# A cumulative-difference product as two fp32r passes, with its operand split on GpSimd

## The chip, the cores and the metric

One Trainium2 chip, all 8 cores. Each core runs the same program on its own inputs: four cores share one of two sequences, and each of the four repeats the first two layers of its sequence and then keeps its own 256 tokens. The metric is the device time of the slowest core, in microseconds (us).

## The reference, cut to what matters

Four blocks follow one another, each with a residual and a layer norm: two layers of a Mamba-2 state space model, a ternary feed-forward block, an RWKV-like attention, and a routed mixture of experts. The change lies in the Mamba layers. In the reference they are a scan over tokens:

```python
def step(state, inputs):
    dA_t, dt_t, x_t, B_t, C_t = inputs          # dA = exp(dt * A)
    state = dA_t[:, :, None, None] * state + (dt_t[:, :, None] * x_t)[..., None] * B_t[:, None, None, :]
    y_t = jnp.einsum('bhpn,bn->bhp', state, C_t)
    return (state, y_t)
```

## The kernel before, in words

The 1024 tokens of a sequence go through each of the two Mamba layers in two tiles of 512 (n = 0 to 3 over both layers), and each tile in four chunks of 128 tokens (g = 0 to 15 over both layers). Inside a chunk the scan is done as matrix products. The decay between token s and token t of a chunk is the exponential of a sum of the steps `a = dt * A` from s+1 to t. It is computed for all pairs and all four heads at once:

- `steps(g)`, on GpSimd (L310), multiplies the chunk's 128 x 4 values of `a`, spread over 128 columns, with a triangular mask `tri`. The result `st` is 128 x 512.
- `differences(g)`, on TensorE (L585), multiplies the other triangular mask, `low`, with `st`. The sum over the partitions lands in the PSUM bank `p_diff`.
- `between(g)`, on ScalarE (L1142), takes the exponential: `L`.
- `masked(g)`, on GpSimd (L336), multiplies `L` with the products of the chunk's B and C rows (`gm`, L1562 on VectorE), giving `mt`.
- `chunk_back(g)`, on TensorE (L608 to L619), forms the chunk's output and its addition to the state. VectorE's own `chunk_back(g)` adds it to the faded state (L1588), and GpSimd's `fade(g)` (L354) fades the state for the next chunk. GpSimd's `decayed(g)` (L345) prepares the operand of the addition to the state.

`st`, `L` and `mt` are rings of two buffers. `p_diff` is one bank: `differences(g)` waits until `between(g-1)` has read it, and `steps(g)` until `differences(g-2)` is done. Around this stand the projections of the next tile (L551, L562, L578), the causal convolutions on VectorE (L1552, nine for each tile), the gated norm on ScalarE, and the output projection (L637). GpSimd's other work in this stretch is `carried_taps` (five tiny products, L322 to L329), `diagonal` and `gated_wout` (L410, L417, four products of 128 x 128 each), `add_input` (L362), and for the feed-forward block `ffn_input` (L369) and `hidden_squares`.

Every engine runs its calls in an order that is written out by hand, one list of calls for each engine, and waits on semaphores where it needs another engine's result. So a call that waits holds up all calls behind it on its engine. `stay_warm` is a product of constants that nobody reads, put where TensorE would otherwise stand still.

The feed-forward block already has products in fp32r (L670, L671): an operand is split into a part that fp32r holds exactly and a remainder, and two passes are added up in PSUM. All other products named here are in fp32.

Of the kernel before, what the change touches and what calls it, by code (L numbers as in the profile page):

```python
# [75 lines left out]
def program(nc, d):  # L76
    with ExitStack() as ctx:
# [11 lines left out]
        def sems(names):  # L89
# [69 lines left out]
        st, L, mt = ring("st", 2, [P, NH, Q]), ring("L", 2, [P, NH, Q]), ring("mt", 2, [P, NH, Q])  # L159
# [71 lines left out]
        (st_ready, diff_full, L_ready, gt_full, gm_ready, gt_free, mt_ready, y_full, ds_full, faded_ready, state_ready,  # L231
         yo_ready, yt_ready, yg_ready, ss_ready, turn_full, yT_ready, o_full, lss_ready, r2_ready, h_ready, hx_ready) = sems(
            "st diff_f L gt_f gm gt_free mt y_f ds_f faded state yo yt yg ss turn_f yT o_f lss r2 h hx")
# [68 lines left out]
        def _(pool):  # L302
            v = nc.gpsimd

            def steps(g):

                n, c = divmod(g, NC)
                at(pool, a_ready, n + 1)
                at(pool, diff_full, g - 1)
                v.tensor_tensor(st[g % 2][:, :, :], a[n % 2][:, c, :].unsqueeze(2).broadcast_to([P, NH, Q]),  # L310
                                tri.unsqueeze(1).broadcast_to([P, NH, Q]), ALU.mult).then_inc(st_ready, 1)
# [118 lines left out]
            gated_wout(1)  # L430
            steps(2)
            diagonal(1)
            steps(3)
            masked(0)
            decayed(0)
            decayed(1)
            masked(1)
            fade(1)
            fade(2)
            decayed(2)  # L440
            masked(2)
            steps(4)
            steps(5)
            masked(3)
            fade(3)
            decayed(3)
            decayed(4)
            masked(4)
            steps(6)
            steps(7)  # L450
            decayed(5)
            fade(4)
            fade(5)
            masked(5)
            fade(6)
            masked(6)
            decayed(6)
            steps(8)
            carried_taps(1)
            fade(7)  # L460
            masked(7)
            decayed(7)
            steps(9)
            steps(10)
            add_input(0)
            masked(8)
            decayed(8)
            decayed(9)
            masked(9)
            fade(9)  # L470
            decayed(10)
            steps(11)
            masked(10)
            add_input(1)
            fade(10)
            masked(11)
            decayed(11)
            steps(12)
            fade(11)
# [3 lines left out]
            decayed(12)  # L483
            fade(12)
            masked(13)
            decayed(13)
            fade(13)
# [3 lines left out]
            ffn_input(0)  # L491
            decayed(15)
            fade(14)
            hidden_squares(0, 0)
            hidden_squares(0, 1)
            hidden_sum(0)
            fade(15)
            masked(15)
            make_late()
            ffn_input(1)  # L500
# [12 lines left out]
            join_own(4)  # L513
            weigh_values(5)
            weigh_values(6)
            join_own(5)
            weigh_values(7)
# [6 lines left out]
        def _(pe):  # L524
# [296 lines left out]
            stay_warm(p_out)  # L821
            stay_warm(p_out)
            stay_warm(p_out)
# [3 lines left out]
            project_x(0, 2)  # L827
            project_x(0, 0)
            stay_warm(p_out)
            stay_warm(p_out)  # L830
            stay_warm(p_out)
            differences(0)
            project_x(0, 1)
            differences(1)
            sums(0)
# [10 lines left out]
            project_x(1, 0)  # L846
            project_x(1, 1)
            chunk_front(1)
# [4 lines left out]
            chunk_back(1)  # L853
            chunk_front(3)
            project_out(0)
            differences(3)
            turn_y(1)
            project_x(1, 2)
            project_out(1)
            chunk_back(2)  # L860
            project_z(1, 0)
            project_z(1, 1)
            chunk_back(3)
            turn_y(2)
            chunk_front(4)
# [1356 lines left out]
```

## Time and profile before

| | |
|---|---|
| median of the runs shown | 210.33 us |
| lowest of the runs shown | 209.91 us |
| the profiled execution's own time | 209.48 us |
| its span, first to last instruction, slowest core | 206.9 us |
| spans of the eight cores | 204.4 to 206.9 us |
| busy: TensorE, VectorE, ScalarE, GpSimd | 189.9, 163.6, 123.0, 101.6 us |

The span is what the trace covers; the profiled execution's own time is 2.6 us longer. The two Mamba layers reach from about 12 us to about 118 us of the span, the feed-forward block overlaps them at the end, attention lies between about 118 us and 187 us, and the experts come last. The names of the engines in the rows are PE (TensorE matmuls), PEld (TensorE weight loads), DVE (VectorE), ACT (ScalarE), POOL (GpSimd).

### The profile page before, as it was taken

How to read it: one execution, taken by the hardware profiler on the slowest of the kernel's cores; microseconds unless marked ns; L12 is line 12 of the kernel's file. 1: busy time of each engine (PE TensorE's matmuls, PEld its weight loads, DVE VectorE, ACT ScalarE, POOL GpSimd, SP SyncE). 2: the span in 40 equal slices, each digit the busy share in tenths (PEclk: the TensorE clock that was granted, in tenths of full speed). 3: DMA queues.
4: the chain of work that ended last, by engine and by line, in shares of the span. 5: the costliest groups of instructions: out<-in, count | busy, mean ns of one | idle time of the engine just before them, and what ended most of it. 6: DMA issues, size and time to landing. Idle time of an engine off the chain costs nothing.

```text
span 206.9 us, 3827 instructions; the slowest of 8 cores (204.4 to 206.9 us)
## 1 busy us (share of the span) xinstructions
PE 189.9 (92%) x1148; PEld 151.3 (73%) x1148; DVE 163.6 (79%) x449; ACT 123.0 (59%) x306; POOL 101.6 (49%) x130
## 2 busy tenths in 40 slices
PE   7799999999999899999999889999999987787990
PEld 3457797887689678787789657976688786686880
DVE  6289299879899886977957871967689999984983
ACT  2269848862779747996556447534766438824430
POOL 0079649276477787509994036400275973520000
PEclk9999999999999999999999999969999999999999
DMA  5999900000000000000000000000000000000000
GB/s 130 303 313 272 337 26 2 2 3 0 2 3 0 0 0 3 3 0 0 3 0 0 5 0 2 0 0 3 2 0 0 3 0 2 3 0 0 0 0 25
DMA packets 3706, 7.49 MB, mean 36 GB/s; under 512 B 1507, under 2 KB 1763, under 8 KB 3559
## 3 DMA queue, kind: packets, MB, share of 16 engines
q1 hardware_dynamic: 3687, 7.26, 11.5%
q8 instruction: 9, 0.15, 0.3%
q14 instruction: 10, 0.08, 0.1%
HBM read 7.12 MB, written 0.13 MB: 35 GB/s over the span
## 4 chain that ended last, share of the span: by engine, by line
PE 53%; DVE 20%; issue 11%; ACT 10%; DMA 3%; POOL 1%; SPq 1%; DVEq 0%; ACTq 0%
DVE acc L1552 4%; PE p_y L615 4%; PE turn L723 3%; PE p_diff L585 3%; DMA row<-in_row 3%; PE turn L562 3%; PE p_out L637 2%; DVE run L1778 2%; PE p_ds L619 2%; PE p_diff L780 2%; PE p_y L610 2%; PE turn L736 2%; PE p_ds L813 2%; PE turn L680 2%; PE p_y L608 2%
## 5 line engine op out<-in xcount | busy, mean ns | idle before, releaser
L1552 DVE SCALAR_TENSOR_TENSOR acc<-turn,par,acc 128x511 f32<-128x511 f32 (+2 forms) x36 | 25.6, 741 | 2.1 <-ACT acc L1129 1.9
L336 POOL TENSOR_TENSOR mt<-gm,L 128x512 f32<-128x512 f32 x16 | 20.7, 1296 | 12.1 <-ACT decay L1137 6.3
L310 POOL TENSOR_TENSOR st<-a,cst 128x512 f32<-128x512 f32 x16 | 16.5, 1040 | 13.2 <-DVE a L1536 12.5
L397 POOL TENSOR_TENSOR w<-w,val 128x512 f32<-128x512 f32 x8 | 11.1, 1389 | 23.2 <-DVE w L1766 23.2
L1167 ACT ACT_TABLE_LOAD x14 | 18.0, 1283 | 0.2
L585 PE MATMUL p_diff<-st,cst 128*128 128x512 f32 x32 | 16.5, 597 | 0.0
L615 PE MATMUL p_y<-xdt,mt 128*128 128x64 f32 x128 | 16.1, 269 | 0.0
L615 PEld LDWEIGHTS p_y<-xdt,mt 128*128 128x128 f32 x128 | 15.6, 192 | 0.0
L403 POOL TENSOR_TENSOR w<-run,w 128x512 f32<-128x512 f32 x8 | 12.5, 1572 | 5.2 <-DVE run L1778 5.2
L1778 DVE TENSOR_TENSOR_SCAN run<-keep,w 128x514 f32<-128x514 f32 x8 | 13.7, 1727 | 0.0
L345 POOL TENSOR_TENSOR xdec<-xdt,decay 128x256 f32<-128x256 f32 x16 | 10.1, 630 | 7.2 <-ACT L L1142 5.3
L354 POOL TENSOR_TENSOR faded<-state,decay 128x256 f32<-128x256 f32 x14 | 9.0, 645 | 8.7 <-DVE state L1588 8.7
L637 PEld LDWEIGHTS p_out<-wout,yT 128*128 128x128 f32 x64 | 8.9, 191 | 4.5 <-ACT yT L1189 2.9
L562 PE MATMUL turn<-u,win 128*128 128x512 f32 x24 | 11.7, 595 | 0.0
L1142 ACT ACTIVATE L<-p_diff 128x512 f32<-128x512 f32 x16 | 9.4, 589 | 3.0 <-PE p_diff L585 2.0
L723 PE MATMUL turn<-watt,mix_k 128*128 128x512 f32 x18 | 10.2, 650 | 0.8 <-ACT ew L1246 0.8
L736 PE MATMUL turn<-vt,ew 128*128 128x129 f32 x72 | 10.0, 280 | 0.6 <-DVE ew L1726 0.6
L637 PE MATMUL p_out<-wout,yT 128*128 128x128 f32 x64 | 10.1, 280 | 0.5 <-ACT yT L1189 0.5
L619 PE MATMUL p_ds<-xdec,btok 128*128 128x256 f32 x32 | 10.4, 407 | 0.0
L736 PEld LDWEIGHTS turn<-vt,ew 128*128 128x128 f32 x72 | 9.2, 196 | 1.6 <-issue 1.4
L1129 ACT ACTIVATE acc<-turn,par 128x512 f32<-128x512 f32 x12 | 9.3, 771 | 1.4 <-PE turn L562 1.4
L610 PEld LDWEIGHTS p_y<-diag,xs 128*128 128x128 f32 x64 | 9.5, 191 | 0.7
(288 smaller groups left out, 546.3 us busy)
## 6 DMA issues: line engine op xcount, KB each, us to landing
watt<-in_watt SPq DMA_DIRECT2D x1, 1536.0 KB
win<-in_win SPq DMA_DIRECT2D x2, 322.0 KB, 6.3
x<-in_x SPq DMA_DIRECT2D x2, 256.0 KB, 4.3
wvn<-in_wvn SPq DMA_DIRECT2D x1, 512.0 KB
wo<-in_wo SPq DMA_DIRECT2D x1, 512.0 KB
gproj<-in_gproj SPq DMA_DIRECT2D x1, 512.0 KB
uproj<-in_uproj SPq DMA_DIRECT2D x1, 512.0 KB
dproj<-in_dproj SPq DMA_DIRECT2D x1, 512.0 KB
```

The lines of the kernel that those rows point to most:

```text
L310: v.tensor_tensor(st[g % 2][:, :, :], a[n % 2][:, c, :].unsqueeze(2).broadcast_to([P, NH, Q]), tri.unsqueeze(1).broadcast_to([P, NH, Q]), ...
L336: v.tensor_tensor(mt[g % 2][:, :, :], gm[g % 2][:, :].unsqueeze(1).broadcast_to([P, NH, Q]), L[g % 2][:, :, :], ALU.mult).then_inc(mt_read ...
L562: mm(turns[XBANK[i]][:, :], win[:, n // NT, lo:lo + P], u[:, :], start=True, stop=True).then_inc(x_full[i], 1)
L585: mm(p_diff[:, :, :], low, st[g % 2][:, :, :], start=True, stop=True).then_inc(diff_full, 1)
L615: last = mm(p_y[:, 0, h, :], mt[b][:, h, :], xdt[b][:, h, :], start=False, stop=True, skip_group_check=True)
L619: mm(p_ds, btok[b][:, :], xdec[b][:, :, :], start=True, stop=True).then_inc(ds_full, 1)
L637: last = mm(p_o, yT[g % 2][:, i, :], wout[:, g // NK, i, :], start=(i == 0), stop=(i == 1))
L723: mm(p_keys[i][h], mix_k[:, k], watt[:, 0, n], start=True, stop=False)
L736: last = mm(m_at(f_), ew[i % 2][:, f_ * P:(f_ + 1) * P], vt[:, i, :], start=(i == 0 and f_ % FPB == 0), stop=(i == NPREV - 1), skip_group_ ...
L1167: act.preload_act_table_set(name + "_and_others")
L1552: v.scalar_tensor_tensor(acc[:, j, late:], turns[XBANK[i]][:, 0:TT - late], par[:, l, w:w + 1], acc[:, j, late:], ALU.mult, ALU.add).then_ ...
L1778: v.tensor_tensor_scan(flat(run[f_]), flat(keep), w4[f_][:, 0:2, :].rearrange("p a t -> p (a t)"), 0.0, ALU.mult, ALU.add)\
```

## The change

`st` becomes two tiles in fp32r, `st_hi` and `st_lo`. For each tile of 512 tokens, a new function `split_steps(n)` on GpSimd copies the 128 x 16 values of `a` to fp32r (`a_hi`) and subtracts (`a_lo`). `steps(g)` then makes two masked products instead of one. `differences(g)` makes two fp32r products, added up in `p_diff`, instead of one fp32 product; its mask is copied once to fp32r (`low_r`). All four engines' lists of calls are in a new order; each list holds the same calls as before, with the four calls of `split_steps` added, and the same number of `stay_warm` (56).

```diff
-        st, L, mt = ring("st", 2, [P, NH, Q]), ring("L", 2, [P, NH, Q]), ring("mt", 2, [P, NH, Q])
+        st_hi, st_lo = ring("st_hi", 2, [P, NH, Q], F32R), ring("st_lo", 2, [P, NH, Q], F32R)
+        a_hi, a_lo, low_r = ring("a_hi", 2, [P, NC, NH], F32R), ring("a_lo", 2, [P, NC, NH], F32R), sb("low_r", [P, P], F32R)
+        L, mt = ring("L", 2, [P, NH, Q]), ring("mt", 2, [P, NH, Q])
...
+            def split_steps(n):
+
+                at(pool, a_ready, n + 1)
+                at(pool, st_ready, 2 * NC * (n - 1))
+                v.tensor_copy(a_hi[n % 2][:, :, :], a[n % 2][:, :, :]).then_inc(split_step, 1)
+                pool.wait_ge(split_step, 2 * n + 1)
+                v.tensor_tensor(a_lo[n % 2][:, :, :], a[n % 2][:, :, :], a_hi[n % 2][:, :, :].bitcast(F32), ALU.subtract).then_inc(split_step, 1)
+
             def steps(g):
 
                 n, c = divmod(g, NC)
-                at(pool, a_ready, n + 1)
+                at(pool, split_step, 2 * (n + 1))
                 at(pool, diff_full, g - 1)
-                v.tensor_tensor(st[g % 2][:, :, :], a[n % 2][:, c, :].unsqueeze(2).broadcast_to([P, NH, Q]),
-                                tri.unsqueeze(1).broadcast_to([P, NH, Q]), ALU.mult).then_inc(st_ready, 1)
+                for part, out in ((a_hi, st_hi), (a_lo, st_lo)):
+                    v.tensor_tensor(out[g % 2][:, :, :], part[n % 2][:, c, :].bitcast(F32).unsqueeze(2).broadcast_to([P, NH, Q]),
+                                    tri.unsqueeze(1).broadcast_to([P, NH, Q]), ALU.mult).then_inc(st_ready, 1)
...
+            pool.wait_ge(s_cst, 16)
+            v.tensor_copy(low_r[:, :], low).then_inc(low_set, 1)
+            diagonal(0)
+            split_steps(0)
             steps(0)
             steps(1)
-            diagonal(0)
+            steps(2)
+            steps(3)
             gated_wout(0)
-            carried_taps(0)
             gated_wout(1)
...
             def differences(g):
 
-                at(pe, st_ready, g + 1)
+                if g == 0:
+                    pe.wait_ge(low_set, 1)
                 at(pe, L_ready, g)
-                mm(p_diff[:, :, :], low, st[g % 2][:, :, :], start=True, stop=True).then_inc(diff_full, 1)
+                at(pe, st_ready, 2 * g + 1)
+                mm(p_diff[:, :, :], low_r[:, :], st_hi[g % 2][:, :, :], start=True, stop=False)
+                at(pe, st_ready, 2 * g + 2)
+                mm(p_diff[:, :, :], low_r[:, :], st_lo[g % 2][:, :, :], start=False, stop=True).then_inc(diff_full, 1)
```

GpSimd's list of calls in the Mamba layers is then, in full:

```
diagonal(0) split_steps(0) steps(0) steps(1) steps(2) steps(3) gated_wout(0) gated_wout(1)
decayed(0) masked(0) masked(1) decayed(1) diagonal(1) fade(1) carried_taps(0) masked(2) fade(2)
decayed(2) split_steps(1) decayed(3) steps(4) masked(3) fade(3) steps(5) steps(6) decayed(4)
masked(4) fade(4) steps(7) decayed(5) add_input(0) masked(5) masked(6) fade(5) decayed(6) fade(6)
split_steps(2) steps(8) masked(7) decayed(7) steps(9) fade(7) steps(10) masked(8) decayed(8)
masked(9) decayed(9) fade(9) add_input(1) steps(11) decayed(10) masked(10) fade(10)
carried_taps(1) fade(11) masked(11) decayed(11) split_steps(3) steps(12) steps(13) steps(14)
masked(12) decayed(12) decayed(13) fade(12) masked(13) steps(15) masked(14) decayed(14) fade(13)
hidden_squares(0, 0) hidden_squares(0, 1) decayed(15) fade(14) hidden_sum(0) ffn_input(0)
masked(15) fade(15)
```

Near the end of attention, VectorE's `clip_own(7)` moves from behind `den_own(3)` to behind `den_own(1)`, and GpSimd's `weigh_values(7)` from behind `join_own(5)` to ahead of it. The other moves in the lists shift calls by a few places.

## Rows read from the trace of the kernel before

**Rows 1.** The page: busy time by engine, and the chain's shares by engine.

```profile
PE 189.9 (92%) x1148; PEld 151.3 (73%) x1148; DVE 163.6 (79%) x449; ACT 123.0 (59%) x306; POOL 101.6 (49%) x130
...
PE 53%; DVE 20%; issue 11%; ACT 10%; DMA 3%; POOL 1%; SPq 1%; DVEq 0%; ACTq 0%
```

**Rows 2.** Windows, core 0: busy us (count) of PE, PEld, DVE, ACT, POOL; PE clock; DMA.

```profile
21.00:116.00 95.00, 93.61 (x602) 76.77 (x600) 79.53 (x234) 65.18 (x159) 61.15 (x73) 1.00 0.06 20
133.00:140.00 7.00, 7.00 (x34) 5.31 (x35) 4.55 (x22) 2.23 (x8) 0.00 (x0) 0.76 0.00 0
```

**Rows 3.** Timeline of TensorE: start, us, line; an fp32 difference and its follower.

```profile
76.65 1.02 PE L585 MATMUL p_diff<-st,cst 128*128 128x512 f32 x2
77.52 0.61 PE L637 MATMUL p_out<-wout,yT 128*128 128x128 f32 x4
```

**Rows 4.** Timeline of TensorE: the fp32r products of the feed-forward block.

```profile
103.56 0.40 PE L670 MATMUL turn<-xf_hi,up_t 128*128 128x512 f32 x1
103.80 0.40 PE L671 MATMUL turn<-xf_lo,up_t 128*128 128x512 f32 x1
104.03 0.38 PE L628 MATMUL p_out<-cst,yg 128*128 128x128 f32 x2
```

**Rows 5.** The chain in order of time: first and last of its eight differences.

```profile
20.94 0.87 PE p_diff L585 x2
...
101.27 0.87 PE p_diff L585 x2
```

**Rows 6.** Groups by line and form, TensorE: busy us, mean ns.

```profile
L585 PE MATMUL p_diff<-st,cst 128*128 128x512 f32 x32 | 16.5, 597 | 0.0
...
L724 PE MATMUL turn<-dkr,ages_r 66*128 66x512 f32 x9 | 7.8, 865 | 0.0
```

**Rows 7.** Groups by line and form, GpSimd: busy us, mean ns, idle before.

```profile
L336 POOL TENSOR_TENSOR mt<-gm,L 128x512 f32<-128x512 f32 x16 | 20.7, 1296 | 12.1 <-ACT decay L1137 6.3 <-issue 3.0 <-DVE gm L1562 2.9
L310 POOL TENSOR_TENSOR st<-a,cst 128x512 f32<-128x512 f32 x16 | 16.5, 1040 | 13.2 <-DVE a L1536 12.5 <-PE p_diff L585 0.8
L403 POOL TENSOR_TENSOR w<-run,w 128x512 f32<-128x512 f32 x8 | 12.5, 1572 | 5.2 <-DVE run L1778 5.2
...
L410 POOL TENSOR_SCALAR diag<-cst,par 128x128 f32<-128x128 f32 x4 | 2.4, 603 | 0.0
...
L322 POOL TENSOR_TENSOR carry<-hist,par 128x9 f32<-128x9 f32 x2 | 0.4, 203 | 0.0
```

**Rows 8.** Timeline of GpSimd: its first products, and where it stood idle.

```profile
11.85 2.04 POOL L310 TENSOR_TENSOR st<-a,cst 128x512 f32<-128x512 f32 x2 [10.92 <-DVE a L1536]
...
20.68 1.04 POOL L310 TENSOR_TENSOR st<-a,cst 128x512 f32<-128x512 f32 x1
23.25 1.26 POOL L336 TENSOR_TENSOR mt<-gm,L 128x512 f32<-128x512 f32 x1 [1.53 <-DVE gm L1562]
...
42.79 0.61 POOL L345 TENSOR_TENSOR xdec<-xdt,decay 128x256 f32<-128x256 f32 x1 [5.25 <-ACT L L1142]
...
92.72 1.27 POOL L336 TENSOR_TENSOR mt<-gm,L 128x512 f32<-128x512 f32 x1 [6.25 <-ACT decay L1137]
```

**Rows 9.** Single lines of VectorE: duration ns, least, median and most.

```profile
L1519 DVE TENSOR_SCALAR xn<-h,mv,rs x8: 338/342/651, 46.6 to 75.4; 128x128 f32<-128x128 f32 x8
...
L1679 DVE TENSOR_TENSOR hsq<-hid x4: 953/1085/1752, 107.8 to 130.3; 128x512 f32<-128x512 f32 x4
```

**Rows 10.** Timeline of VectorE near the end of attention.

```profile
174.56 1.67 DVE L1786 SCALAR_TENSOR_TENSOR er<-w,prev,er 128x256 f32<-128x256 f32 x4
176.14 0.42 DVE L1766 TENSOR_SCALAR w<-w 128x512 f32<-128x512 f32 x1
```

**Rows 11.** Timeline of GpSimd: its last value product.

```profile
176.65 1.36 POOL L397 TENSOR_TENSOR w<-w,val 128x512 f32<-128x512 f32 x1 [4.04 <-DVE w L1766]
```

**Rows 12.** Cores: span, mean granted TensorE clock.

```profile
core 0: 206.9 us, clock 0.991
...
core 3: 205.0 us, clock 0.999
```

More of the change, by code:

```diff
@@ L423, in _ @@
             v.memset(X2T[:, T + 1:], 0.0).then_inc(zeros_set, 1)
+            pool.wait_ge(s_cst, 16)
+            v.tensor_copy(low_r[:, :], low).then_inc(low_set, 1)
+            diagonal(0)
+            split_steps(0)
             steps(0)
             steps(1)
-            diagonal(0)
+            steps(2)
+            steps(3)
             gated_wout(0)
-            carried_taps(0)
[L430 to L438, printed above, removed]
+            gated_wout(1)
+            decayed(0)
+            masked(0)
+            masked(1)
+            decayed(1)
+            diagonal(1)
+            fade(1)
+            carried_taps(0)
+            masked(2)
             fade(2)
             decayed(2)
-            masked(2)
+            split_steps(1)
+            decayed(3)
             steps(4)
-            steps(5)
             masked(3)
             fade(3)
-            decayed(3)
+            steps(5)
+            steps(6)
             decayed(4)
             masked(4)
-            steps(6)
+            fade(4)
             steps(7)
             decayed(5)
-            fade(4)
+            add_input(0)
+            masked(5)
+            masked(6)
             fade(5)
-            masked(5)
+            decayed(6)
             fade(6)
-            masked(6)
-            decayed(6)
+            split_steps(2)
             steps(8)
-            carried_taps(1)
-            fade(7)
             masked(7)
@@ L463, in _ @@
             steps(9)
+            fade(7)
             steps(10)
-            add_input(0)
             masked(8)
             decayed(8)
+            masked(9)
             decayed(9)
-            masked(9)
             fade(9)
+            add_input(1)
+            steps(11)
             decayed(10)
-            steps(11)
             masked(10)
-            add_input(1)
             fade(10)
+            carried_taps(1)
+            fade(11)
             masked(11)
             decayed(11)
+            split_steps(3)
             steps(12)
-            fade(11)
             steps(13)
@@ L483, in _ @@
             decayed(12)
+            decayed(13)
             fade(12)
             masked(13)
-            decayed(13)
-            fade(13)
             steps(15)
@@ L1027, in _ @@
             stay_warm(turns[1])
+            att_start()
+            stay_warm(turns[1])
+            stay_warm(turns[1])
+            stay_warm(turns[1])
+            stay_warm(turns[1])
+            stay_warm(turns[1])
+            stay_warm(turns[1])
+            att_out(0)
+            stay_warm(turns[1])
+            att_out(1)
+            stay_warm(turns[1])
+            stay_warm(turns[1])
+            stay_warm(turns[1])
+            stay_warm(turns[1])
+            stay_warm(turns[1])
+            stay_warm(turns[1])
+            stay_warm(turns[1])
+            att_out(2)
+            att_out(3)
+            att_out(4)
+            att_out(5)
+            att_out(6)
+            att_out(7)
             stay_warm(turns[1])
@@ L1414, in _ @@
             tables("natural_log_exp")
+            squares(12)
+            squares(13)
+            gated_rstd(12)
+            between(15)
+            age_rows()
+            hidden_root(0)
             take_y(13)
```

402 lines of the change are left out of this document (187 added, 215 removed).

## The prediction, made before the change ran

> **What bounds the kernel now.** I read the page first, for busy time by engine and for the chain that ended last: TensorE is busy 92% of the span and holds 53% of the chain, VectorE 79% and 20%; GpSimd is busy 49% and holds 1% of the chain [rows 1]. That is an average over stages, so the second view is the windows. I cut the stretch in which the changed work lies, 21 to 116 us, where both Mamba layers run at steady pace: TensorE is busy 93.61 of 95 us at the full clock, VectorE 79.53, GpSimd 61.15 [rows 2]. The third view is TensorE's timeline in that stretch, where a busy share can be checked: if each group starts when the one before it has used up its own columns, the engine works and doesn't wait. The difference at 76.65 lasts 1.02 us as a record, but the next product starts 0.87 us after it [rows 3], and the whole stretch looks like that. The end of a record overlaps with its follower, so the price of a product is the distance between starts and not its duration. TensorE's queue is thus the bound of this stretch, with VectorE behind it (79.53/95 = 84%).
>
> The chain says the same with a reservation: of the 16 differences it holds eight, the first at 20.94 and the last at 101.27 [rows 5]. Between them it runs over VectorE and ScalarE for some stretches (convolutions, table loads, norms), chiefly where a new tile is brought in. There TensorE is full as well, but something else is as late.
>
> **The change, part by part.**
>
> *Two fp32r passes instead of one fp32 product.* The price of the fp32 product is 0.87 us [rows 3]. The fp32r product of the same size (128 x 512) stands in the feed-forward block: two passes start at 103.56 and 103.80, and the next product at 104.03 [rows 4]. A pair of passes costs 0.47 us, and each difference saves 0.40. Differences 0 and 1 lie before 21 us, where TensorE fills its time with `stay_warm`; they give nothing. The other 14 give 14 x 0.40 = 5.6 us, if TensorE stays the bound throughout. The lower end is the eight on the chain: 8 x 0.40 = 3.2 us. The upper end is all 16: 6.4 us. I take 5.6, because TensorE is full in the whole stretch.
>
> *Second masked product.* Each `steps` gets a second product of 128 x 512. The form of the first, with both inputs spread out, takes 1.04 us [rows 7]. That an fp32r result takes as long no row shows; the bounds are 1.04 and the slowest GpSimd product of that size, 1.57 (L403), whose inputs are both full tiles. I take 1.04, the row of the same inputs. Twelve calls (4 to 15) fall into the stretch: 12 x 1.04 = 12.5 us.
>
> *Splitting.* `split_steps` is two products of 128 x 16 with a wait between. The nearest row is `carried_taps` with 128 x 9: 0.20 us [rows 7]; with the wait some 0.45 us, and three calls in the stretch make 1.4 us. For `low_r`, a copy of 128 x 128, the nearest row is `diagonal` at 0.60 us [rows 7]; it stands, with `diagonal(0)`, in the 10.92 us in which GpSimd waits for the first `a` [rows 8] and costs nothing.
>
> *The start.* GpSimd gets `a` at 11.85 [rows 8]. The new list has split 0 (0.45) and steps 0 to 3 (8 x 1.04 = 8.3), so until 20.6; both `gated_wout` (4 x 0.60 = 2.4) until 23.0; then `decayed(0)`. The first `masked` began at 23.25, after 1.53 us of idle for `gm` [rows 8]; now it begins at about 23.6, with `decayed(0)` already done, which before came behind it. The first difference ends some 0.6 us later (0.45 + 1.04 for its second part, less what TensorE saves and begins early), hidden as `L(0)` isn't used before `masked(0)`. I count nothing. `diagonal(1)` (1.2) and `carried_taps(0)` (5 x 0.20 = 1.0) move into the stretch; what waits for them, the second layer's diagonal product and the second tile's last taps, comes later.
>
> *GpSimd's load.* 61.15 [rows 2] + 12.5 + 1.4 + 1.2 + 1.0 + 1.9 (the part of `gated_wout` after 21) - 0.7 (the part of `steps(3)` that lay there) = 78.5 us, in a stretch of 95 - 5.6 = 89.4: 88%. It was 64%. Behind `steps` in its queue stand `masked`, `decayed` and `fade`, for which TensorE and VectorE wait. Their cover is GpSimd's idle time: 5.25 us before 42.79 and 6.25 us before 92.72 alone [rows 8], and in the new list `steps(4)`, and `steps(12)` and `steps(13)`, stand in these gaps. So I count no direct stall.
>
> *VectorE beside a busier GpSimd.* VectorE instructions with all their operands in SBUF don't keep their duration here: the norm's products take 342 ns as a rule and once 651, the squares 953 at best and 1752 at worst [rows 9]. I put the excess down to GpSimd, which was at work beside them; busy for more of the time, it will meet them more often. Between nothing and 5.9 us (19 such VectorE instructions in the stretch, 8 norms, 4 of the feed-forward norm, 2 squares and their sum, 4 ternary, each delayed by 651 - 342 = 0.31), I take one more of the size of the worst square, 1752 - 953 = 0.8 us.
>
> *The new order elsewhere.* It holds the same calls. Near the end of attention, GpSimd's last value product starts at 176.65, after 4.04 us of idle [rows 11], released by a clip at 176.14 that stood behind four products of 0.42 us [rows 10]. The clip now stands behind two, so both can start 0.8 us earlier, and the chain behind it (join, scan, join) with it. As other work may come between, I take half: 0.4 us. The other moves I count as nothing, with 1 us to either side.
>
> *The clock.* Core 0 falls to the lower level for a part of 133 to 140 us (mean 0.76 of full speed, so half of the time at 1.2 GHz) with TensorE busy throughout [rows 2]. Its span is 206.9 us against 205.0 on core 3, whose clock stayed up [rows 12]. Should the new order avoid that, up to 1.9 us are to be won; I count none, as the same calls stand ahead of that place.
>
> **Sum.** -5.6 + 0.8 - 0.4 = -5.2 us. The profiled execution took 209.48, so 204.3. The runs shown stand at 209.91 and 210.33 (one far off left aside); the middle of the three is 209.91, 0.43 above the profiled one, so I predict 204.7 us, 2.5% less. A change of about 2%, 4.2 us, is what measuring this kernel can tell from none: faster means under 205.7, slower over 214.1.
>
> **The rivals.**
>
> *Only the chain's differences count.* Where a tile is brought in, VectorE's convolutions and ScalarE's tables are as late as TensorE, and what TensorE saves there becomes idle time. For it: only eight on the chain [rows 5]. Against it: TensorE was full there too, so calls that it holds can move up. -3.2 + 0.8 - 0.4 = -2.8: 207.1 us.
>
> *VectorE is held up by GpSimd.* The row that speaks for it is the norm's 651 ns against 342 [rows 9]. If half of the 19 instructions get such a delay on the path, that is 2.9 us instead of 0.8: 206.8 us. The Trainium skill, "Advanced Engine Details and Errata", Mode Summary, has the rule for it: the second port of VectorE is shared with GpSimd, and two-port VectorE instructions and GpSimd's block each other; rows 9 agree as far as they go.
>
> *GpSimd becomes the bound.* The place is its queue between `steps` and the `fade` and `decayed` behind it: the state of chunk g+1 needs `fade`, `decayed` delays the addition, and TensorE waits for both. If each second product and split is paid in full, that is 12.5 + 1.4 - 5.6 = 8.3 us on top: 209.48 + 8.3 + 0.43 = 218.2 us. It decides once GpSimd has no idle time left: 89.4 - 78.5 = 10.9 us over 24 products, 0.45 us each, so at 1.49 us per product. L403 at 1.57 lies beyond, L310 at 1.04 well below [rows 7]. Against it is also the 1% that GpSimd has of the chain; for it, that a queue that is 88% full and works in strict order will be late at times.
>
> *The passes aren't shorter.* The fp32r product of the keys (L724) has a mean of 0.87 us per record [rows 6]. If each pass of the differences took half of the fp32 product, TensorE would save nothing: 0.8 - 0.4 = +0.4, 210.3 us. Against it is the distance of starts [rows 4]; a record of L724 begins while the product before it still runs.
>
> **How the numbers follow.** The forecast 0.57, with 200.8 to 206.5 as its own range: the low end has 16 differences (6.4), no hindrance, 0.8 from the end of attention and 1.9 from the clock (209.9 - 9.1); the high end has 1 us lost to the order and another 0.8 to VectorE. Of it 0.51 lie under 205.7. Only the chain's differences 0.15, VectorE held up 0.07, passes not shorter 0.06, GpSimd as the bound 0.15. Faster 0.51; same 0.06 + 0.15 + 0.07 + 0.06 = 0.34; slower 0.15. The range for 8 in 10 is 200.8 to 211.0: it takes in the first four cases with 0.7 us to spare and leaves out GpSimd as the bound.
>
> **What would show it.** In the changed trace, two records of the differences should be followed by the next product 0.47 us after the first's start; TensorE should still be busy over 95% in the Mamba layers; `chunk_back(15)`'s products should come about 5 us earlier in the span; the masked products should last 1.04 us. If GpSimd is the bound, `fade` and `decayed` start with no idle before them, TensorE shows waits for GpSimd at L608, L615 and L619, and GpSimd's share of the chain rises from 1% to over 10%. If only the chain's differences count, TensorE's idle time in the stretch rises by over 2 us, released by VectorE and ScalarE. The prediction is wrong above all if masked products in fp32r are slow, or if the new order elsewhere moves more than 1 us.

## The result, and the profile after

| | before | after |
|---|---|---|
| median of the runs | 210.23 us | 216.26 us |
| the profiled execution's own time | 209.48 us | 216.38 us |
| spans of the eight cores | 204.4 to 206.9 us | 209.8 to 214.4 us |
| mean granted clock of the cores | 0.989 to 1.000 | 0.960 to 0.984 |

The changed kernel takes 1.0276 times as long, with a 95% interval of 1.0246 to 1.0305. Ratios here and below leave out runs that a lower clock on some cores made slower throughout. The forecast was 204.7 us and its range ended at 211.0, so it was wrong in sign.

The page of the slowest core (core 3), against [rows 1]: TensorE is busy for about as long, but the span is longer. GpSimd is busy 21 us more, and VectorE 5. In the chain TensorE gives share to VectorE, and GpSimd rises from 1% to 4%. The line in the middle is the granted clock in 40 slices: three stretches aren't at the full clock.

```profile
PE 191.6 (89%) x1148; PEld 154.8 (72%) x1148; DVE 168.5 (79%) x449; ACT 124.5 (58%) x306; POOL 122.7 (57%) x155
...
PEclk9959999999699999999999999999999999979999
...
PE 46%; DVE 26%; ACT 10%; issue 10%; POOL 4%; DMA 3%; SPq 1%; DVEq 0%; ACTq 0%; POOLq 0%
```

The windows of core 0, with the columns of [rows 2] (the clock is the third number from the end). The steady stretch of the Mamba layers begins some 4 us later than before and ends later still, so the first window is cut from 25 us.

```profile
25.00:120.00 95.00, 88.23 (x572) 73.93 (x571) 81.49 (x219) 63.85 (x154) 74.76 (x96) 0.98 0.02 7
...
6.00:12.00 6.00, 3.90 (x19) 3.27 (x18) 1.19 (x6) 0.95 (x3) 1.19 (x2) 0.79 1.03 333
12.00:18.00 6.00, 6.00 (x20) 3.29 (x19) 3.74 (x14) 3.15 (x10) 4.45 (x6) 0.64 0.99 296
...
54.00:60.00 6.00, 5.74 (x24) 4.27 (x25) 4.66 (x12) 3.80 (x8) 2.54 (x4) 0.73 0.00 0
...
186.00:192.00 6.00, 5.45 (x30) 4.98 (x29) 6.00 (x12) 2.84 (x8) 1.69 (x2) 0.72 0.01 3
```

TensorE is busy 88 us of 95 instead of 93.6. What the passes save is there, as idle time.

**The passes.** TensorE's timeline on core 0: a difference and the product behind it. From the first pass to the next product it is 0.55 us (77.06 to 77.61), against 0.87 [rows 3] and the 0.47 of the feed-forward pair [rows 4].

```profile
77.06 0.48 PE L604 MATMUL p_diff<-st_hi,low_r 128*128 128x512 f32 x1
77.38 0.39 PE L606 MATMUL p_diff<-st_lo,low_r 128*128 128x512 f32 x1
77.61 0.28 PE L667 MATMUL turn<-asum,cst 128*128 128x2 f32 x2
```

**GpSimd's products.** Groups by form on core 0, against [rows 7]: busy us, mean ns. The masked products in fp32r take 1.04 to 1.07 us, the two parts of the splitting 0.20 and 0.22.

```profile
L347 POOL TENSOR_TENSOR mt<-gm,L 128x512 f32<-128x512 f32 x16 | 21.0, 1315 | 4.0 <-DVE gm L1583 2.7 <-issue 1.3
...
L321 POOL TENSOR_TENSOR st_hi<-a_hi,cst 128x512 fp32r<-128x512 f32 x16 | 17.1, 1067 | 1.5 <-PE p_diff L606 1.2
L321 POOL TENSOR_TENSOR st_lo<-a_lo,cst 128x512 fp32r<-128x512 f32 x16 | 16.6, 1039 | 0.0
...
L313 POOL TENSOR_TENSOR a_lo<-a,a_hi 128x16 fp32r<-128x16 f32 x4 | 0.9, 222 | 0.3
```

**The start.** First TensorE on core 0: one `stay_warm` (L801) stands behind the input transposes where there were four, TensorE is idle for 2.10 us until 9.55 (before, 1.34 us at this place), and six products of the input projections, 2.80 us on core 2 with its clock up, take 4.75. Then GpSimd on core 2: `decayed(0)` waits for `btok`, and `masked(0)`, which doesn't need it, waits behind it, until 24.84; e10 below shows how little hangs on that.

```profile
7.06 0.39 PE L801 MATMUL p_out<-cst 128*128 128x128 f32 x2
9.55 1.84 PE L568 MATMUL turn<-win,u 128*128 128x4 f32 x8 [2.10 <-ACT u L1131]
...
12.24 4.75 PE L579 MATMUL turn<-u,win 128*128 128x512 f32 x6
```

```profile
24.27 0.61 POOL L356 TENSOR_TENSOR xdec<-xdt,decay 128x256 f32<-128x256 f32 x1 [1.12 <-DVE btok L1588]
24.84 2.50 POOL L347 TENSOR_TENSOR mt<-gm,L 128x512 f32<-128x512 f32 x2
```

**The norm of the third tile**, on core 7. The rows are of GpSimd, VectorE and TensorE. They answer to [rows 9]: the four norm products take 3.52 us; before, the same four took 1.73 (the line at the end). TensorE's transposes show their rhythm: each of the last two waits 0.89 us, and they start 1.22 us apart, as long as a GpSimd product lasts.

```profile
48.15 1.04 POOL L321 TENSOR_TENSOR st_lo<-a_lo,cst 128x512 fp32r<-128x512 f32 x1
49.15 0.61 POOL L356 TENSOR_TENSOR xdec<-xdt,decay 128x256 f32<-128x256 f32 x1
49.72 1.26 POOL L373 TENSOR_TENSOR hx<-h,x 128x512 f32<-128x512 f32 x1
50.94 1.26 POOL L347 TENSOR_TENSOR mt<-gm,L 128x512 f32<-128x512 f32 x1
...
48.75 3.52 DVE L1540 TENSOR_SCALAR xn<-h,mv,rs 128x128 f32<-128x128 f32 x4 [0.60 <-ACT rs L1111]
52.20 0.28 DVE L1583 TENSOR_TENSOR gm<-p_gt,cst 128x128 f32<-128x128 f32 x1
...
49.89 0.33 PE L559 MATMUL turn<-cst,xn 128*128 128x128 f32 x1 [0.18 <-DVE xn L1540]
51.11 0.33 PE L559 MATMUL turn<-cst,xn 128*128 128x128 f32 x1 [0.89 <-DVE xn L1540]
52.33 0.33 PE L559 MATMUL turn<-cst,xn 128*128 128x128 f32 x1 [0.89 <-DVE xn L1540]
```

```profile
45.48 1.73 DVE L1519 TENSOR_SCALAR xn<-h,mv,rs 128x128 f32<-128x128 f32 x4
```

The spans, against [rows 12]: no core of any run of the changed kernel had a clock above 0.984.

```profile
core 0: 213.9 us, clock 0.960
...
core 7: 209.8 us, clock 0.984
```

### The profile page after: what moved, and what is told of

Same layout as the page of the kernel before. It is cut to its first block, busy times and chain, and to the rows that moved or that the text cites. A ratio compares the mean times of both kernels' runs of the same rounds, so it can differ in the third digit from the quotient of the medians.

```text
span 214.4 us, 3855 instructions; the slowest of 8 cores (209.8 to 214.4 us)
## 1 busy us (share of the span) xinstructions
PE 191.6 (89%) x1148; PEld 154.8 (72%) x1148; DVE 168.5 (79%) x449; ACT 124.5 (58%) x306; POOL 122.7 (57%) x155
## 4 chain that ended last, share of the span: by engine, by line
PE 46%; DVE 26%; ACT 10%; issue 10%; POOL 4%; DMA 3%; SPq 1%; DVEq 0%; ACTq 0%; POOLq 0%
PE turn L579 6%; DVE run L1799 4%; DVE acc L1573 3%; PE p_y L636 3%; DMA row<-in_row 3%; PE p_out L658 2%; DVE xn L1540 2%; PE p_ds L834 2%; PE p_ds L793 2%; PE turn L701 2%; PE turn L757 2%; PE turn L819 2%; DVE xf L1686 2%; PE p_ds L640 2%; DVE er L1807 2%
## 5 line engine op out<-in xcount | busy, mean ns | idle before, releaser
L1573 DVE SCALAR_TENSOR_TENSOR acc<-turn,par,acc 128x511 f32<-128x511 f32 (+2 forms) x36 | 26.3, 744 | 5.1 <-ACT acc L1150 4.7
L408 POOL TENSOR_TENSOR w<-w,val 128x512 f32<-128x512 f32 x8 | 12.4, 1556 | 21.1 <-DVE w L1787 21.1
L321 POOL TENSOR_TENSOR st_hi<-a_hi,cst 128x512 fp32r<-128x512 f32 x16 | 17.1, 1066 | 1.8 <-PE p_diff L606 1.6
L321 POOL TENSOR_TENSOR st_lo<-a_lo,cst 128x512 fp32r<-128x512 f32 x16 | 16.6, 1038 | 0.0
L579 PE MATMUL turn<-u,win 128*128 128x512 f32 x24 | 14.7, 733 | 0.4 <-ACT zs L1169 0.4
L1799 DVE TENSOR_TENSOR_SCAN run<-keep,w 128x514 f32<-128x514 f32 x8 | 12.7, 1599 | 0.0
L380 POOL TENSOR_SCALAR X<-s,fmv,frs 128x128 f32<-128x128 f32 x8 | 7.4, 931 | 8.3 <-ACT froot L1221 8.3
L793 PE MATMUL p_ds<-wo,w 128*128 128x128 f32 x32 | 6.4, 359 | 3.9 <-DVE w L1813 3.8
```

The lines of the kernel that those rows point to most:

```text
L321: v.tensor_tensor(out[g % 2][:, :, :], part[n % 2][:, c, :].bitcast(F32).unsqueeze(2).broadcast_to([P, NH, Q]), tri.unsqueeze(1).broadcast ...
L408: v.tensor_tensor(w[:, :, 0, :], w[:, :, 1, :], val[f_][:, :].unsqueeze(1).broadcast_to([P, 2, OWN]), ALU.mult)\
L579: mm(turns[XBANK[i]][:, :], win[:, n // NT, lo:lo + P], u[:, :], start=True, stop=True).then_inc(x_full[i], 1)
L1573: v.scalar_tensor_tensor(acc[:, j, late:], turns[XBANK[i]][:, 0:TT - late], par[:, l, w:w + 1], acc[:, j, late:], ALU.mult, ALU.add).then_ ...
L1799: v.tensor_tensor_scan(flat(run[f_]), flat(keep), w4[f_][:, 0:2, :].rearrange("p a t -> p (a t)"), 0.0, ALU.mult, ALU.add)\
```

## The experiments

Two measures stand beside the ratios. The first is the start of VectorE's gated product `yg` of a chunk, read from the timelines (median of eight cores, us): it shows where in the Mamba layers a kernel falls behind.

| `yg` of chunk | 0 | 1 | 4 | 5 | 8 | 12 | 15 |
|---|---|---|---|---|---|---|---|
| before | 26.5 | 30.7 | 49.6 | 54.3 | 70.7 | 96.5 | 116.4 |
| after | 30.5 | 35.6 | 55.8 | 61.9 | 76.2 | 102.8 | 123.4 |
| e4 old order, TensorE alone | 27.6 | 31.8 | 50.8 | 55.5 | 71.7 | 97.0 | 117.3 |
| e5 old order, GpSimd alone | 30.0 | 34.1 | 55.2 | 59.9 | 77.7 | 105.6 | 126.2 |
| e2 new order, old arithmetic | 30.6 | 35.8 | 55.1 | 60.9 | 75.8 | 102.8 | 123.0 |
| e3 fillers at the start | 28.2 | 33.3 | 53.5 | 59.2 | 73.4 | 100.1 | 120.6 |
| e7 GpSimd clear of the norms | 29.0 | 34.1 | 52.4 | 58.0 | 73.2 | 98.4 | 120.2 |
| e10 mended order | 28.2 | 33.0 | 51.3 | 56.9 | 72.1 | 97.3 | 118.6 |

The second is the span of a core at like clock, over all cores and runs of a kernel, against the kernel before on the same chip (number of cores in brackets). It separates, roughly, what the clock costs from what the order of work costs: inside the first column the clocks of before are still a little higher (0.985 in the mean on the chip of e7) than those of the changed kernel (0.979).

| kernel | clock 0.97 to 0.99 | clock 0.994 and more |
|---|---|---|
| before (chip of e7, e8) | 207.8 (66) | 205.3 (87) |
| after (another chip) | 211.6 (21) | none |
| e7 | 209.0 (40) | 206.0 (1) |
| e8 | 209.1 (24) | 206.3 (33) |
| before (chip of e10 to e12) | 207.8 (96) | 205.6 (84) |
| e10 mended order, full change | 208.6 (26) | 206.4 (54) |
| e11 mended order, old arithmetic | 208.8 (28) | 206.5 (65) |
| e12 mended order, TensorE alone | 204.9 (15) | 202.8 (24) |

### The parts alone: e1, e2, e4, e5

e1 has the old order with the whole arithmetic; e2 the new order with the old arithmetic; e4 the old order with one masked product in fp32r that both passes read (the remainder is left out, and the exponents come out doubled); e5 the old order with splitting and second product, which nobody reads, and the fp32 difference, which still waits for both products.

```diff
 e1, e5: GpSimd's old list, with
+            split_steps(n)                      # ahead of steps(4 * n)
 e4, e6, e12: steps(g) makes st_hi only, and
+                mm(p_diff[:, :, :], low_r[:, :], st_hi[g % 2][:, :, :], start=True, stop=False)
+                mm(p_diff[:, :, :], low_r[:, :], st_hi[g % 2][:, :, :], start=False, stop=True).then_inc(diff_full, 1)
```

> The calls in the order of the kernel before, with the new arithmetic: splits, two masked products and two fp32r passes; each split stands ahead of the first steps call of its tile. Theory A, the second masked products on GpSimd hold VectorE and the queue up: slower than before by 3 to 8 us, 213 to 218. Theory B, the new order is what costs: faster than before by 4 to 5 us, about 205.

> The new order of calls with the arithmetic of before: one masked product, one fp32 product, no splits. Theory A, GpSimd's second products: within 1 us of before, 209 to 211. Theory B, the new order: slower by 5 us or more, 215 or over. Theory C, only the fewer stay_warm calls at the start cost, by a lower TensorE clock there: slower by 2 to 3 us, 212 to 213, with the mean clock below 1.00 between 6 and 18 us on most cores.

> The order of before with TensorE's part of the change alone: one masked product, written in fp32r, and two fp32r passes that both read it, so the exponents come out doubled and the remainder is left out; no splits. If TensorE bounds the Mamba layers as the prediction said: 16 x 0.40 less 0.8 for the start, so 4 to 6 us faster, 204 to 206. If only the differences on the chain count: 2.5 to 3.5 us faster, about 207. If something else takes over at once: within 1 us of before.

> The order of before with GpSimd's part alone: splits, and the second masked product into a tile that nobody reads; TensorE keeps the fp32 product of the whole steps, and waits for both. Theory A: slower by 5 to 12 us, 215 to 222, with the norm's four products on VectorE several times their 1.1 to 1.7 us. If GpSimd's idle time covers the second products, as the prediction said: within 1 us of before.

Measured, as ratios to before: e2 1.0274 (1.0191 to 1.0356), e4 0.9914 (0.9866 to 0.9963), e5 1.0386 (1.0309 to 1.0464). e1 has no ratio; its median was 222.84 us against 211.99, and on the 15 cores with a clock of 0.994 or more its span was 215.3 us against 205.4 for before. By the same measure e5 stands at 214.6 us (19 cores). So in the old order the whole change costs some 10 us, and TensorE's saving takes nothing off GpSimd's price.

TensorE's saving alone is worth 0.9%, 1.8 us, by the ratio, but only 0.5 us at a clock of 0.994 or more (204.9 us on 37 cores, against 205.4 on 55), and in the chunks next to nothing: from `yg(0)` to `yg(15)` it is 89.7 us against 89.9. The window of core 0 in e4, a little later than in [rows 2], and the longest of TensorE's waits there (before, it waited 0.8 us for `h` and nowhere for `xs`):

```profile
22.00:117.00 95.00, 91.36 (x605) 77.07 (x604) 79.57 (x233) 65.61 (x160) 61.70 (x74) 1.00 0.06 21
```

```profile
PE p_out L634 <- DVE h L1612: 1.0, 3, 0.5
PE p_gt L600 <- ACT xs L1170: 0.5, 1, 0.5
```

TensorE became 2.25 us less busy and the layers no shorter: where it waits, it waits for VectorE and ScalarE, which were as late. GpSimd's work alone costs 3.9% in the old order. Of its 9.8 us at chunk 15, 3.5 are there at chunk 0, where GpSimd has no idle time from 11.20 to 29 us and `masked(0)` starts at 25.66. Over the other 6.3 us lie the norm's products at the new tiles, which grew by 3.8 us: they take 2.92 and 3.71 us instead of 1.73 and 1.11:

```profile
25.66 1.27 POOL L347 TENSOR_TENSOR mt<-gm,L 128x512 f32<-128x512 f32 x1
```

```profile
49.89 2.92 DVE L1534 TENSOR_SCALAR xn<-h,mv,rs 128x128 f32<-128x128 f32 x4
...
80.03 3.71 DVE L1534 TENSOR_SCALAR xn<-h,mv,rs 128x128 f32<-128x128 f32 x4 [0.60 <-ACT rs L1105]
```

The new order alone costs 2.7%, as much as the whole change, and falls behind at the same chunks: 4.1 us at chunk 0, and 2.4 more up to chunk 15 (92.3 us from `yg(0)` to `yg(15)` on every core, against 89.9). The fourth tile's norm products grow in it as in the changed kernel, where they take 3.19 us; the third tile's hardly do, without second products on GpSimd. Core 7:

```profile
50.74 1.82 DVE L1519 TENSOR_SCALAR xn<-h,mv,rs 128x128 f32<-128x128 f32 x4 [0.60 <-ACT rs L1090]
...
77.40 3.17 DVE L1519 TENSOR_SCALAR xn<-h,mv,rs 128x128 f32<-128x128 f32 x4
```

### The clock and the norms: e3, e6, e7, e8

```diff
 e3, e8: TensorE's list
             turn_in(0)
             stay_warm(p_out)
+            stay_warm(p_out)
+            stay_warm(p_out)
+            stay_warm(p_out)
             project_dt(0)
 e7, e8: GpSimd's list
             decayed(5)
-            add_input(0)
+            pool.wait_ge(xn_ready, 12)
             masked(5)
...
             fade(6)
+            add_input(0)
...
             fade(9)
-            add_input(1)
-            steps(11)
+            pool.wait_ge(xn_ready, 16)
             decayed(10)
             masked(10)
+            steps(11)
...
             decayed(11)
+            add_input(1)
 e8: 16 more stay_warm ahead of own_decay(7), att_out(0) and att_out(3)
```

> The changed kernel with four constant products instead of one behind the first input transposes, as before the change. Clock theory: seven of eight cores fell to the lower clock at 9 to 17 us because TensorE stood idle some 2.3 us there; with the fillers back the clock stays up at the start, the first chunks come about 2 us earlier, and the time is about 214 us against 216.3 (ratio to before 1.017). Rival (the start is late because of the order of calls, not of the clock): 1.025 to 1.03 as now.

> New order, one masked product in fp32r read by both passes; the split and the remainder's product are left out. If GpSimd's added work is what costs time inside the new order, this is 2 to 5 us faster than the changed kernel (ratio 1.005 to 1.018). If the order and the clock cost it by themselves, it stays at 1.02 to 1.03, like the new order with the old arithmetic (1.027).

> The changed kernel with GpSimd kept off its big products while VectorE makes the norm products of tiles 2 and 3: it waits for them ahead of its product for chunk 5 and ahead of chunk 10's calls, and the two additions of the input and the steps of chunk 11 move behind. Theory that VectorE's norm products wait for whole GpSimd products: the four norm products of tile 2 fall from 3.5 us to 2 or less, of tile 3 from 3.2 to 1.5 or less, TensorE's idle time there goes, and the time falls by 2 to 4 us (ratio 1.01 to 1.02). Rival (GpSimd's full queue is the bound, so what it waits it pays later): no gain, 1.025 to 1.035.

> The two edits together (fillers at the start, GpSimd clear of the norms), and 16 more constant products in TensorE's idle time at the end of attention. If clock and norms carry the loss, the granted clock comes back to 0.99 or more on most cores and the time is 210 to 212 us (ratio 1.000 to 1.01). If the order of calls itself costs the rest, it stays above 1.015.

e3 has no ratio: in three of its four runs (224.24 to 225.63 us) two or four cores had a mean clock under 0.86. The fourth took 215.75 us, 1.019 of the median of before, and its trace tells the mechanism. On all eight cores the clock is 1.00 from 6 to 18 us, and the chunks come 2.3 us earlier from the first on. TensorE was still idle 1.56 us there, against 2.10.

```profile
6.00:12.00 6.00, 4.44 (x29) 3.44 (x28) 1.42 (x8) 1.31 (x4) 1.28 (x3) 1.00 1.02 320
12.00:18.00 6.00, 5.77 (x34) 4.05 (x33) 5.89 (x16) 4.33 (x12) 5.78 (x8) 1.00 0.98 313
```

```profile
9.56 1.02 PE L568 MATMUL turn<-win,u 128*128 128x4 f32 x8 [1.56 <-ACT u L1134]
...
10.97 2.80 PE L579 MATMUL turn<-u,win 128*128 128x512 f32 x6
```

e7: 1.0110 (1.0055 to 1.0164) against 1.0276 for the changed kernel, each against before on its own chip: 1.7%, 3.5 us. Not all of that is GpSimd's waiting. The edit begins at chunk 5, but e7's traced run is 1.5 us ahead at chunk 0 already. At like clock the difference is 2.6 us (second table). From `yg(0)` to `yg(15)` the changed kernel takes 92.4 us on the three cores whose clock stayed up in the layers and 93.5 to 94.0 on the other five; e7 takes 90.2 us on four cores and 91.2 on the four whose clock fell there. The norm's products of the third tile fall from 3.52 to 1.62 us, those of the fourth from 3.19 to 1.11. On core 7 GpSimd stands idle 0.67 us for it, and TensorE's 0.89 us waits are gone:

```profile
49.16 1.62 DVE L1542 TENSOR_SCALAR xn<-h,mv,rs 128x128 f32<-128x128 f32 x4 [0.60 <-ACT rs L1113]
...
50.86 2.52 POOL L347 TENSOR_TENSOR mt<-gm,L 128x512 f32<-128x512 f32 x2 [0.67 <-DVE xn L1542]
...
50.32 0.84 PE L561 MATMUL turn<-cst,xn 128*128 128x128 f32 x3 [0.18 <-DVE xn L1542]
```

With these waits the second fall of the clock goes too: 1.00 from 50 to 62 us on all eight cores, against 0.86 on five of eight after the change. So it was the norm, through TensorE's idle time, that cost the clock there. On four of e7's cores a fall came near 103 us instead, where the changed kernel had none. That e7 waits and wins refutes the rival that GpSimd's queue was the bound at these places.

e8: 1.0067 (1.0024 to 1.0109). The clock is 1.00 from 184 to 198 us on all eight cores, against 0.88 on six of eight; at like clock it equals e7.

e6 (1.0065, 0.9998 to 1.0132) against after and e2: the middle values say that in this order TensorE's saving is worth 2.1% and GpSimd's added work costs 2.1%, but their intervals are wide; e10 to e12 ask again.

### Mending the rest: e9 to e12

e10 is e8 with `masked(0)` ahead of `decayed(0)`, two more fillers at the start and seven between 115 and 133 us. e11 and e12 have its order with the old arithmetic and with TensorE's part alone. e9 is the kernel before with seven fillers in that same stretch.

```diff
 e10, e11, e12: GpSimd's list
-            decayed(0)
             masked(0)
+            decayed(0)
             masked(1)
 e9: TensorE's list of before, e.g.
             keys(0, 0)
+            stay_warm(flat4(p_diff), G)
+            stay_warm(flat4(p_diff), G)
+            stay_warm(flat4(p_diff), G)
             keys(0, 1)
```

> The kernel before with 7 more constant products in TensorE's idle time between 115 and 133 us. Clock theory: the drop at 134 to 138 us, which the profile before shows on cores 0 and 2, follows idle TensorE time in that stretch; with the fillers it becomes rarer, the slowest core is 0.5 to 2 us faster (ratio 0.990 to 0.998). Rival (the drop doesn't hang on this idle time, or the fillers delay the work behind them): 1.000 or a little more.

> The changed kernel with all mends: GpSimd clear of the norms, masked(0) ahead of decayed(0) (it waited 1.5 us for an operand that only decayed(0) needs), six constant products at the start, 16 at the end of attention, 7 between 115 and 133 us. If those were the whole loss, the chunks come no later than before and the ratio to before is 0.985 to 1.000. If the order of calls keeps a cost of its own, 1.002 to 1.008.

> The same mended order with the old arithmetic (one masked product, one fp32 product). If TensorE's 0.40 us per difference count on the path in this order and GpSimd's second products are hidden, it is 2 to 5 us slower than the mended kernel with the new arithmetic. If the one pays for the other, it is within 1 us of it.

> The same mended order with one masked product in fp32r read by both passes; split and remainder's product are left out. What it gains over the mended kernel with the full arithmetic is the price of GpSimd's added work: 2 to 4 us if that still costs path time, under 0.5 us if it is hidden. What it gains over the mended order with the old arithmetic is what TensorE's saving is worth there: up to 5.6 us.

Measured: e9 0.9933 (0.9884 to 0.9982), e10 1.0012 (0.9970 to 1.0054), e11 1.0028 (0.9981 to 1.0075), e12 0.9828 (0.9765 to 0.9892). e9 is 0.7% faster than before: 51 of its 96 cores kept a clock of 0.994 or more, against 84 of 232 of before, at nearly the same span (205.8 and 205.6 us).

In the mended order the new arithmetic has no price and no gain (e10 against e11). The order itself keeps a small one: at like clock e10 and e11 take 0.8 to 1.0 us more than before (second table). The ratios hide it, because the clock stays up on more cores, 54 of 96 in e10; fillers do that for the kernel before too, as e9 shows. TensorE's part is worth 2.0% (e12 against e11), GpSimd's costs 1.8% (e12 against e10). The windows of core 0, e10 and then e11: TensorE 4.2 us less busy, GpSimd 14 us more, and the layers equally long.

```profile
21.00:116.00 95.00, 89.53 (x588) 75.11 (x588) 79.91 (x223) 65.76 (x160) 77.60 (x99) 1.00 0.08 24
```

```profile
21.00:116.00 95.00, 93.70 (x589) 75.40 (x588) 78.13 (x223) 67.26 (x158) 63.65 (x82) 1.00 0.07 23
```

A part of GpSimd's price shows on TensorE. In differences 8 and 12 of e10 the second pass waits for the second masked product; on all eight cores it starts 0.86 to 0.91 us behind the first pass, where it is 0.31 to 0.34 in most others. That is some 1.1 us of the 3.9 (1.8%). In the changed kernel TensorE doesn't wait for GpSimd there. Core 0:

```profile
59.52 0.47 PE L606 MATMUL p_diff<-st_hi,low_r 128*128 128x512 f32 x1
60.43 0.51 PE L608 MATMUL p_diff<-st_lo,low_r 128*128 128x512 f32 x1 [0.43 <-POOL st_lo L321]
...
88.03 0.58 PE L606 MATMUL p_diff<-st_hi,low_r 128*128 128x512 f32 x1
88.89 0.50 PE L608 MATMUL p_diff<-st_lo,low_r 128*128 128x512 f32 x1 [0.28 <-POOL st_lo L321]
```

Moving `masked(0)` ahead gave almost nothing. From VectorE's `gm(0)` to `yg(0)` it is 4.03 us before, 4.86 after the change and 4.80 in e10.

### Where GpSimd's price lies: e13 to e17

e13 and e15 move the remainder's product of seven chunks to ScalarE; e14 and e16 put five chunks back to the old arithmetic; e17 is e10 again, beside e15 and e16.

```diff
 e13, e15: ScalarE, for g in 3, 7, 9, 10, 11, 14, 15
+                for h in range(NH):
+                    f(st_lo[g % 2][:, h, :], tri, ACT.Copy, scale=a_lo[n % 2][:, c, h:h + 1].bitcast(F32)).then_inc(rem_ready, 1)
 e14, e16: TensorE, for g in 4, 5, 6, 8, 12
+                    mm(p_diff[:, :, :], low, st[g % 2][:, :, :], start=True, stop=True).then_inc(diff_full, 1)
```

> The mended kernel with the remainder's product of seven chunks (3, 7, 9, 10, 11, 14, 15) made by ScalarE in its idle time (four scaled copies of 128 x 128, about 1 us). Theory that GpSimd's total load costs the time (and with it the holding up of VectorE): seven of sixteen second products leave GpSimd, so some 1.5 us of the 3.9 come back (ratio to before 0.990 to 0.996). Theory that only the products in the dense stretches of GpSimd's queue cost: no gain over the mended kernel (1.000 to 1.004), as these seven lie where GpSimd had idle time behind them.

> The mended kernel with five chunks (4, 5, 6, 8, 12) back at one masked product and one fp32 product, which are those whose second product stands in a dense stretch of GpSimd's queue or just ahead of a waiting difference; the other eleven keep two fp32r passes. Theory of the dense places: 1 to 3 us faster than the mended kernel (ratio to before 0.987 to 0.996), although TensorE gives back 5 x 0.40 us. Theory of the total load: five products less on GpSimd against 2.0 us more on TensorE, no gain (0.999 to 1.003).

> The kernel with seven remainder products on ScalarE once more, on the same chip as the next two, because a lower clock over most of the run covered its first measurement. On the cores that kept the clock it took 204.6 us of span against 205.4 for the kernel before. If the total load of GpSimd is what costs, the ratio to before is 0.990 to 0.997 and it is 2 to 3 us faster than the mended kernel; if only the dense places cost, it equals the mended kernel.

> The kernel with five chunks back at the old arithmetic, on the same chip. Total load: within 1 us of the mended kernel (ratio 0.998 to 1.003). Dense places: 1 to 3 us faster than the mended kernel.

> The mended kernel on the same chip as the two others, as their measure: 1.000 to 1.003 as before.

The medians were 223.61, 225.40, 224.21, 225.60 and 224.43 us, because in all but one of these runs (e17's 213.07) some pairs of cores ran at a lower clock from about 15 to 174 us; the kernel before didn't, in 22 runs on the same two chips, and e10 had done so in one of 12 runs on a third. Core 0 of e17:

```profile
12.00:18.00 6.00, 5.98 (x33) 4.33 (x32) 5.89 (x16) 4.36 (x12) 5.84 (x8) 0.89 0.96 288
18.00:24.00 6.00, 5.78 (x27) 4.04 (x25) 3.85 (x9) 5.07 (x8) 5.16 (x8) 0.81 1.03 288
...
170.00:176.00 6.00, 6.00 (x29) 4.25 (x29) 5.66 (x7) 3.92 (x9) 4.62 (x3) 0.88 0.00 0
176.00:182.00 6.00, 6.00 (x37) 4.80 (x36) 5.58 (x8) 3.25 (x8) 3.28 (x2) 1.00 0.00 0
```

So only the cores that kept 0.994 or more can be compared. Spans on the chip of e15 to e17: before 205.8 us (35 cores), e17 206.7 (7), e15 204.6 (10), e16 205.6 (8); on that of e13 and e14: before 205.4 (47), e13 204.6 (20), e14 205.5 (9). Seven products off GpSimd give 2.1 us; of the 3.9 us for sixteen, seven would be 1.7. The five in dense places (8 and 12 are among them) give 1.1 us after TensorE has given back some 5 x 0.32 = 1.6, by this estimate 2.7. Together that would be 4.8 us for twelve products, more than all sixteen cost, so the price doesn't add up product by product. With 7 to 10 cores of a kernel, both edits seem to win something, and whether the dense places cost more each isn't shown. As whole-chip times these two kernels are no gain: what makes their clock fall, and e17's, wasn't settled.

## Why the prediction was wrong, step by step

Two steps carry the miss. The new order, counted as nothing, costs 2.7% by itself (e2). And GpSimd's second products, for which no direct stall was counted, cost about as much as the passes save: 2.1% each in the new order by middle values (e6), 1.8% and 2.0% in the mended one (e10 to e12). So nothing was left of the 5.6 us.

- **TensorE's queue as the bound: failed for the old order.** "I take 5.6, because TensorE is full in the whole stretch" was worth about nothing in the chunks there (e4). The trace before showed TensorE busy for 93.61 us of 95, and yet there was slack: e4 saved some 4.5 us of TensorE's work, and its busy time fell by 2.25 us. A record that is longer than the distance to the next start can hide a short wait, as the working itself knew when it called the distance the price; it then used the sum of records as fullness. VectorE, 84% busy with its waits, was as late. The rival that only the chain's differences count had 0.15 and 3.2 us; for the old order even that was too much.
- **The price of a pass pair: mis-sized.** 0.32 us saved per difference, not 0.40 (0.87 less 0.55), so 4.5 us for 14. In an order that uses it, about that comes out: 2.0%, 4.2 us (e12 against e11).
- **GpSimd's prices and load: right.** 1.04 us per product, and 77.60 us of load from 21 to 116 us in e10 against 78.5 predicted. The splitting took 0.59 us from its start to the first masked product (12.22 to 12.81 on core 2), against 0.45.
- **"So I count no direct stall", and 0.8 us for VectorE: failed.** Two groups of norm products grew by 1.8 and 2.1 us, 3.9 in all. The fourth tile's growth comes with the new order alone (e2), the third tile's with the second products (1.82 us in e2, 3.52 after). Each new tile begins with these products, so they lie on the path for the most part: on cores whose clock stayed up the chunks took 2.5 us longer than before, and on such cores e7 got 2.2 of them back (90.2 us). The working treated these meetings as rare and random, from an excess of 0.31 us for one product; but GpSimd's list decides them, and `add_input`, `steps` and `masked` stood right beside the norms. The rule in the Trainium skill, "Advanced Engine Details and Errata", Mode Summary, names this mechanism, and the rows agree: 3.52 us beside GpSimd's products, 1.11 for four when clear of them. The rival built on it had 0.07 and was priced as part of a gain, not against a norm that starts a tile.
- **The start, counted as nothing: failed.** Chunk 0 came 4.0 us later, the largest part of the 7.0 us at chunk 15. e3 shows 2.3 us of it as the clock. That `masked(0)` waits behind `decayed(0)`, which needs VectorE's `btok`, was not followed in the list, but it cost under 0.1 us (e10). What makes up the other 1.7 us wasn't run by itself.
- **"The new order elsewhere", nothing with 1 us to either side, and the clock, none: failed.** The new order alone costs 2.7% (e2). At like clock the changed kernel's span is 3.8 us longer than before (on another chip), so at least some 2 of its 6 us are clock. Three falls stand behind idle TensorE time: at the start (2.1 us idle), behind the norm of the third tile, and at the end of attention. Which `stay_warm` was moved from where could be read from the diff; I had only counted that the number was the same.
- **GpSimd becomes the bound** (0.15, 218.2 us) came nearest in time, but not as described: GpSimd's share of the chain rose to 4% and not over 10%, TensorE's waits in the layers are for VectorE and ScalarE, and a part of the loss could be taken away by letting GpSimd wait. Only e5's first 29 us show it as written.

## What to carry to other kernels

Before a saving on the busiest engine is booked, ask for the next engine's waits: an engine whose records fill a stretch can still have slack, and one kernel with the saving alone, its other costs left out, settles it for that order of work: the same saving gave 0.5 us at a clock of 0.994 or more in the old order, and 3.7 in the mended one. Work that is put on GpSimd is paid where it lies beside VectorE products like the norm's, whose operands are all in SBUF, above all where these begin a new tile; keep it clear of them, even by a wait. Run a change of order alone before it is counted as nothing. Read a change of order for what it does to fillers: the place counts, not their number.

## What the runs showed of the hardware

- A VectorE norm product (128 x 128, SBUF to SBUF) that meets GpSimd products lasts until one of them ends: 3.52 us for four instead of 1.11 when clear; the last three of the four each ended within 0.1 us behind a GpSimd product (core 7 of the changed kernel). In the same stretches products with an operand in PSUM kept their time (`gm` 0.28 and `xdt` 0.41 us before and after), and so did the batch statistics, although they too have all operands in SBUF (0.86 us for four).
- After TensorE had stood idle for 2.10 us, the granted clock had means of 0.79 and 0.64 in the next two windows of 6 us, so some 7 us at the lower level, 1.2 GHz: six projection products took 4.75 us instead of 2.80. With fillers in the gap (1.56 us idle left) it stayed at 1.00 on all eight cores of e3's trace. The length of this idle time doesn't decide it alone: core 2 of the changed kernel stood idle for 2.39 us and kept 1.00, and with fillers two cores of e8 and one of e10 fell there.
- A clock of 0.81, between the two levels, held on pairs of cores for some 160 us in e13 to e17. TensorE was busy for 158.30 us of the 159 on core 0 of e17 (15 to 174 us); on core 4 of the same run, at 1.00, for 153.11. At 174 us it rose to 1.00 with TensorE still busy (6.00 of 6 us). What starts it isn't shown.
